# Attention values computed once per token and moved by DMA to their heads' partitions, in a one-core vision transformer layer

**Profiler page.** The page is one execution under the profiler, slowest core; times in us unless marked ns, Lnnn a source line. Parts: engine busy times, 40 slices in busy tenths (PEclk is TensorE's granted clock), DMA queues, the critical chain, the costliest instruction groups (busy, mean ns, idle before and its releaser), DMA issues.

```text
span 120.4 us, 2668 instructions
## 1 busy us (share of the span) xinstructions
PE 111.6 (93%) x943; PEld 105.3 (87%) x943; DVE 96.8 (80%) x243; ACT 70.8 (59%) x159; POOL 67.2 (56%) x70
## 2 busy tenths in 40 slices
PE   6989959999999999799899999999999999999930
PEld 2479959989999998689899999999999999999930
DVE  6649968978987758678958999996699999897661
ACT  4396656854666636975779566674445339824540
POOL 8797954993899868795051352342346553362300
PEclk9999999999999999999999999999999999999997
DMA  3999960006144543400000000016245300001002
GB/s 88 342 388 426 397 259 0 0 3 171 68 125 120 135 121 111 120 0 5 0 3 0 0 8 0 0 28 161 106 119 180 101 0 8 3 0 65 0 0 86
DMA packets 6061, 11.28 MB, mean 94 GB/s; under 512 B 712, under 2 KB 3232, under 8 KB 6048
## 3 DMA queue, kind: packets, MB, share of 16 engines
q1 hardware_dynamic: 6048, 11.12, 28.4%
HBM read 10.65 MB, written 0.47 MB: 92 GB/s over the span
## 4 chain that ended last, share of the span: by engine, by line
PE 75%; DMA 7%; ACT 4%; DVE 4%; SPq 4%; issue 2%; POOL 1%; DVEq 0%
PE bank L1203 26%; PE bank L1249 15%; PE bank L1065 7%; PE bank L1118 7%; DMA sel_raw<-sel 7%; PE bank L1102 5%; PE bank L1143 3%; SPq L334 2%; PE bank L1129 2%; PE bank L1097 2%; PE bank L1153 1%; ACT sel_sb L518 1%; PE bank L1226 1%; ACT L590 1%; PE bank L1165 1%
## 5 line engine op out<-in xcount | busy, mean ns | idle before, releaser
L449 POOL TENSOR_TENSOR hid_lo<-hid,hid_hi 128x256 fp32r<-128x256 f32 (+1 forms) x23 | 20.4, 894 | 29.2 <-ACT hid_hi L614 28.2
L419 POOL TENSOR_TENSOR experts_lo<-stage,experts_hi 128x704 fp32r<-128x704 f32 x12 | 20.1, 1682 | 5.8 <-ACT experts_hi L530 5.8
L600 ACT ACTIVATE silu<-bank,bg_scaled 128x256 f32<-128x256 f32 (+1 forms) x24 | 12.0, 501 | 10.3 <-PE bank L1203 10.2
L915 DVE SCALAR_TENSOR_TENSOR hid<-up,glu 128x256 f32<-128x256 f32 (+1 forms) x24 | 16.7, 695 | 0.9
L1249 PE MATMUL bank<-experts_hi,hid_lo 128*128 128x192 f32 (+1 forms) x60 | 16.2, 270 | 0.0
L1249 PE MATMUL bank<-experts_lo,hid_hi 128*128 128x192 f32 (+1 forms) x60 | 16.2, 269 | 0.0
L1249 PE MATMUL bank<-experts_hi,hid_hi 128*128 128x192 f32 (+1 forms) x60 | 16.1, 268 | 0.0
L614 ACT ACTIVATE hid_hi<-hid 128x256 fp32r<-128x256 f32 (+1 forms) x24 | 10.6, 447 | 9.1 <-DVE hid L915 8.2
L1203 PE MATMUL bank<-h_ahi,experts_hi 128*128 128x256 f32 (+1 forms) x48 | 15.0, 313 | 0.3 <-ACT silu L600 0.3
L888 DVE TENSOR_SCALAR up<-bank,bu 128x256 f32<-128x256 f32 (+1 forms) x24 | 12.5, 520 | 2.7 <-PE bank L1203 2.7
L1203 PE MATMUL bank<-h_bst,experts_lo 128*128 128x256 f32 (+1 forms) x48 | 14.3, 298 | 0.0
(11 more groups left out here) (168 smaller groups left out, 322.4 us busy)
## 6 DMA issues: line engine op xcount, KB each, us to landing
stage<-w_experts SPq DMA_DIRECT2D x12, 352.0 KB, 3.1
x_raw<-x_t SPq DMA_DIRECT2D x6, 296.0 KB, 5.2
spread<-route_dram SPq DMA_DIRECT2D x8, 168.0 KB, 3.6
sel_raw<-sel SPq DMA_DIRECT2D x1, 768.0 KB, 7.9
spread<-route_dram SPq DMA_DIRECT2D x8, 84.0 KB, 3.6
we_raw<-w_emb SPq DMA_DIRECT2D x1, 480.0 KB, 4.1
wqk_raw<-w_qk SPq DMA_DIRECT2D x1, 384.0 KB, 6.4
out<-result SPq DMA_DIRECT2D x2, 192.0 KB, 2.0
```

Source lines behind the costliest of these rows:

```text
L419: pool.tensor_tensor(experts_lo[:, lot, cols], stage[:, k % STAGES, :], experts_hi[:, lot, cols].bitcast(F32), ALU.subtract).then_inc(spli ...
L449: pool.tensor_tensor(hid_lo[:, r, 0:n], hid[:, r, 0:n], hid_hi[:, r, 0:n].bitcast(F32), ALU.subtract).then_inc(hid_lo_done, 1)
L600: act.activation(silu[:, u % RING, 0:n], bank[GATE_BANK[u % 2]][:, 0:n], ACT.Silu, bias=bg_scaled[:, t:t + 1], scale=ALPHA).then_inc(silu_ ...
L915: dve.scalar_tensor_tensor(out=hid[:, r, 0:n], in0=up[:, u % GU_RING, 0:n], scalar=1.0 - LIMIT, in1=glu[:, r, 0:n], op0=ALU.max, op1=ALU.m ...
```

**Timings so far.**

- median of 3 runs: 122.76 us (122.20 to 124.59)
- the profiled execution: own time, span: 122.19 us, 120.4 us
- TensorE (PE) busy: 93%
- VectorE (DVE), ScalarE (ACT), GpSimd (POOL) busy: 80%, 59%, 56%
- granted TensorE clock, mean of the span: 0.995 of full speed
- embedding, queries and keys: 0 to about 25 us
- attention pairs: about 25 to 54 us
- experts: about 60 to 115 us
- transfers of expert weights: 12 of 352 KB, median 3.1 us from issue to landing

**Task.**

```python
tok = einsum('bnd,de->bne', patches, W_emb) + b_emb            # 16 x 36 x 192
h = concatenate([cls, tok], axis=1) + pos                       # 16 x 37 x 192
q, k, v = (einsum('bnd,hdk->bhnk', h, W) + b for W, b in ...)   # 12 heads of 16
scores = where(causal, einsum('bhqk,bhsk->bhqs', q, k), -inf)
ctx = einsum('bhqs,bhsk->bhqk', softmax(scores / 4), v)
h = layernorm(h + flat(ctx) @ Wo + bo)
top, idx = top_k(h @ Wr + br, 2)                                # 8 experts
gate, up = split(minimum(h @ Wgu + bgu, 7.0)); up = maximum(up, -7.0)
down = ((up + 1) * gate * sigmoid(1.702 * gate)) @ Wd + bd
h = layernorm(h + sum(take(down, idx) * softmax(top)))
```

**Modification.** A matmul now gives the values of two images of a member (74 tokens) with the tokens on the partitions, for both members and all 192 columns; the columns of the value weights are reordered so that each of three heads of a group has a contiguous block. ScalarE evicts such a lot to `token_values`, and six transfers put each head's block on its 37 partitions of `values`. The other places of `values` are zeroed once, half by ScalarE, a quarter each by VectorE and GpSimd. The replication, the masked eviction and their waits go. In TensorE's order the turned probabilities and the contexts come one step later behind the scores (p-3 and p-4), and the rounding of the expert weights is placed anew on ScalarE and GpSimd. The weight operand of the context matmuls now steps through `values` by four elements.

```diff
@@ -54,6 +54,7 @@
 KEYS_ON_ACT = 2
+VLOTS = PAIRS // 2
 LOTS = 6
@@ -149,9 +150,9 @@
             keys = sb(att, "keys", [P, QG, PAIRS, QH, SEQ])
-            values = sb(att, "values", [KEYS, MEMBERS, PAIRS, VG, VW])
+            values = sb(att, "values", [KEYS, MEMBERS, PAIRS, VW * VG])
             queries = sb(att, "queries", [P, QG, PAIRS, PAIR_TOKENS])
-            rep = [sb(att, f"rep_{n}", [P, IMAGES, VH, SEQ], F32R) for n in ("ahi", "alo", "bst")]
+            token_values = sb(att, "token_values", [PAIR_TOKENS, VLOTS, MEMBERS, D])
             wv_hi = sb(att, "wv_hi", [P, 2, D], F32R)
@@ -208,7 +209,9 @@
         qk_ps, q_done, k_done, k_act_done = (sem(n) for n in ("qk_ps", "q_done", "k_done", "k_act_done"))
-        rep_done, v_ps, v_done = sem("rep_done"), sem("v_ps"), sem("v_done")
+        v_ps, v_done = sem("v_ps"), sem("v_done")
+        v_in = [sem(f"v_in{n}") for n in range(VLOTS)]
+        v_zero_act, v_zero_dve, v_zero_pool = sem("v_zero_act"), sem("v_zero_dve"), sem("v_zero_pool")
         scores_ps, top_done, shift_done, exp_done = (
@@ -285,7 +288,7 @@
         QK_BANK = (5, 6, 7, 4, 0, 1)
-        SCORES_BANK, VALUES_BANK, PROBS_BANK, CTX_BANK = (6, 7), (4, 2), 5, 3
+        SCORES_BANK, VALUES_BANK, PROBS_BANK, CTX_BANK = (6, 7), (2, 3, 4, 2), 5, 3
         Y_BANK = (0, 1, 7, 5, 3)
@@ -309,6 +312,7 @@
+        SPLIT_STEPS = (0, 2, 4)
         WARM_UP = 9
@@ -338,13 +342,38 @@
             sp.dma_start(sel_raw[:], sel).then_inc(sel_in, 16)
-            for k in range(PIECES):
+            def piece(k):
                 if k >= STAGES:
                     .then_inc(stage_in[k], 16)
-                if k == STAGES - 1:
-                    sp.dma_start(wo_sb[:], w_o).then_inc(wo_in, 16)
+            def scatter(n):
+                if n == 0:
+                    sp.wait_ge(v_zero_act, 1)
+                    sp.wait_ge(v_zero_dve, 1)
+                    sp.wait_ge(v_zero_pool, 1)
+                sp.wait_ge(v_done, n + 1)
+                for s in range(2):
+                    for v in range(VH):
+                        cols = slice(v * HD * VG, (v + 1) * HD * VG)
+                        sp.dma_start(values[v * SEQ:(v + 1) * SEQ, :, 2 * n + s, cols],
+                                     token_values[s * SEQ:(s + 1) * SEQ, n, :, cols]).then_inc(v_in[n], 16)
+            for k in range(STAGES):
+                piece(k)
+            sp.dma_start(wo_sb[:], w_o).then_inc(wo_in, 16)
+            piece(STAGES)
+            piece(STAGES + 1)
+            scatter(0)
+            scatter(1)
+            piece(STAGES + 2)
+            scatter(2)
+            piece(STAGES + 3)
+            scatter(3)
+            for k in range(STAGES + 4, PIECES):
+                piece(k)
@@ -400,13 +429,6 @@
                                        ALU.subtract).then_inc(wqk_lo_done, 1)
-            pool.wait_ge(h_hi_done, 4)
-            pool.wait_ge(h_lo_done, 4)
-            for dst, src in zip(rep, (h_ahi, h_alo, h_bst)):
-                view = src[:].bitcast(F32).rearrange("d (s k) -> d s k", s=IMAGES)
-                pool.tensor_scalar(dst[:], view.unsqueeze(2).broadcast_to([P, IMAGES, VH, SEQ]), 1.0, 1.0,
-                                   ALU.mult, ALU.mult).then_inc(rep_done, 1)
             pool.memset(ctx_t[:, :, TOKENS:PADDED], 0.0).then_inc(pool_zero, 1)
@@ -420,8 +442,11 @@
-            split_lo(0)
-            split_lo(1)
+            for k in range(3):
+                split_lo(k)
+            pool.memset(values[:, 1, PAIRS // 2:PAIRS, :], 0.0).then_inc(v_zero_pool, 1)
+            split_lo(3)
+            split_lo(4)
             for p in range(PAIRS):
@@ -433,12 +458,12 @@
                     ALU.mult).then_inc(probs_done, 1)
-                if p < PAIRS - 2:
-                    split_lo(p + 2)
-            for k in range(PAIRS, PIECES):
-                if k == PIECES - 1:
-                    pool.wait_ge(router, 5)
-                split_lo(k)
+                if p in SPLIT_STEPS:
+                    split_lo(5 + SPLIT_STEPS.index(p))
+            split_lo(8)
+            split_lo(9)
+            pool.wait_ge(router, 5)
+            split_lo(10)
@@ -453,6 +478,8 @@
                         hidden_lo(v)
+                    if v == 0:
+                        split_lo(PIECES - 1)
@@ -496,6 +523,9 @@
             act.activation(warm[:], eps[:], ACT.Exp).then_inc(warm_done, 1)
+            act.wait_ge(zeros_done, 1)
+            zeros = zeros_bf[0:KEYS, 0:VW * VG].unsqueeze(1).broadcast_to([KEYS, PAIRS, VW * VG])
+            act.activation(values[:, 0], zeros, ACT.Copy).then_inc(v_zero_act, 1)
             for c in range(CHUNKS):
@@ -531,8 +561,8 @@
             act.wait_ge(emb_done, 4)
-            split_hi_piece(0)
-            split_hi_piece(1)
+            for k in range(3):
+                split_hi_piece(k)
@@ -550,41 +580,50 @@
-            for p in range(PAIRS + 3):
+            def values_out(n):
+                act.wait_ge(v_ps, n + 1)
+                act.activation(token_values[:, n].rearrange("t m c -> t (m c)"),
+                               bank[VALUES_BANK[n]][0:PAIR_TOKENS, 0:MEMBERS * D], ACT.Copy).then_inc(v_done, 1)
+            values_out(0)
+            split_hi_piece(3)
+            split_hi_piece(4)
+            for p in range(PAIRS + 4):
                 if p < PAIRS:
                         .then_inc(exp_done, 1)
-                if 2 <= p < PAIRS + 2 and p != PAIRS:
-                    q = p - 2
+                if p < 3:
+                    values_out(p + 1)
+                if 3 <= p < PAIRS + 3 and p != PAIRS + 1:
+                    q = p - 3
                     act.wait_ge(probs_ps, q + 1)
                         .then_inc(probs_t_done, 1)
-                if p >= 3 and p != PAIRS:
-                    q = p - 3
+                if p >= 4 and p != PAIRS + 1:
+                    q = p - 4
                     act.wait_ge(ctx_ps, q + 1)
                                        bias=sm[:, COL["bv"][0] + c:COL["bv"][0] + c + 1]).then_inc(ctx_done, 1)
-                if p < PAIRS - 1:
-                    split_hi_piece(p + 2)
-                if p == PAIRS - 1:
+                if p in SPLIT_STEPS:
+                    split_hi_piece(5 + SPLIT_STEPS.index(p))
+                if p == PAIRS:
                     deviations(0)
-                if p == PAIRS:
+                if p == PAIRS + 1:
                     deviations(1)
-                    split_hi_piece(PIECES - 3)
-                if p == PAIRS + 1:
+                    split_hi_piece(8)
+                if p == PAIRS + 2:
                     h1_rounded(0)
                     deviations(2)
-            split_hi_piece(PIECES - 2)
+            split_hi_piece(9)
             deviations(3)
@@ -603,7 +642,7 @@
             gating(1)
-            split_hi_piece(PIECES - 1)
+            split_hi_piece(10)
@@ -637,6 +676,7 @@
                     h1_rounded(1)
+                    split_hi_piece(11)
                 if u == 8:
@@ -712,7 +752,7 @@
                     rests(n - 1)
-            dve.memset(values[:, :, :, :, VH * HD:VW], 0.0).then_inc(zero_fill, 1)
+            dve.memset(values[:, 1, 0:PAIRS // 2, :], 0.0).then_inc(v_zero_dve, 1)
             for g in range(QG):
@@ -722,18 +762,6 @@
                         .then_inc(k_done, 1)
-            def value_rows(p):
-                dve.wait_ge(v_ps, p + 1)
-                if p == 0:
-                    dve.wait_ge(zero_fill, 3)
-                src = bank[VALUES_BANK[p % 2]][0:KEYS, 0:MEMBERS * D].rearrange("k (s c) -> k s c", c=VH * HD)
-                keep = col("value_mask", KEYS).unsqueeze(1).broadcast_to([KEYS, MEMBERS * VG, VH * HD])
-                dst = values[:, :, p, :, 0:VH * HD]
-                dve.tensor_tensor(dst, src.rearrange("k (m g) c -> k m g c", m=MEMBERS),
-                                  keep.rearrange("k (m g) c -> k m g c", m=MEMBERS), ALU.mult)\
-                    .then_inc(v_done, 1)
@@ -790,16 +818,8 @@
             for p in range(PAIRS + 1):
-                if p == 0:
-                    value_rows(0)
                 pair_step(p)
-                if 1 <= p <= 2:
-                    value_rows(p)
-                if 2 <= p < PAIRS - 1:
-                    value_rows(p + 1)
-                if p == 6:
-                    norm_stats(0)
+            norm_stats(0)
             q = PAIRS - 2
@@ -1103,21 +1123,21 @@
-            def pair_values(p):
-                if p == 0:
-                    pe.wait_ge(rep_done, 3)
+            def token_rows(n):
+                if n == 0:
                     pe.wait_ge(wv_lo_done, 1)
-                    pe.wait_ge(q_done, 2 * QG - 2)
-                if p >= 2:
-                    pe.wait_ge(v_done, p - 1)
+                if n == 2:
+                    pe.wait_ge(q_done, 4)
+                if n == 3:
+                    pe.wait_ge(v_done, 1)
                 for m in range(MEMBERS):
```

(51 more changed lines are left out.)

**Effect.** The kernel now needs 17.9% more time.

| | before | after |
|---|---|---|
| median | 123.16 us (122.20 to 124.59, 4 runs) | 145.88 us (144.14 to 146.50, 4 runs) |
| ratio | | 1.179, 95% interval 1.165 to 1.193 |
| the profiled execution: own time, span | 122.19 us, 120.4 us | 145.40 us, 143.6 us |
| busy: TensorE, VectorE, ScalarE, GpSimd | 93%, 80%, 59%, 56% | 85%, 66%, 51%, 45% |
| granted TensorE clock, mean | 0.995 | 0.855 |

The change made the kernel 18% slower; 119.6 us was forecast.

The account below looks back on a forecast made before the run. TensorE was taken to set the attention's pace, with ScalarE limiting late steps; 3.9 us of values saved - 1.3 lost + 0.5 from the deeper pipeline = 3.1 us, giving 119.6 us, with 8 chances in 10 for 117.6 to 121.8.

Parts of the forecast that it names:

- The scatter has several microseconds before the first contexts need it: Value transfers before the attention's first contexts: slack about equal to the 3.1 us a larger weight transfer takes to land.
- the sum: Whole kernel: 3.9 us saved, minus 1.3 lost in late steps, plus 0.5 from the deeper pipeline, gives 3.1 us gain.
- That removes 3.9 us of TensorE work: Attention on TensorE: values in four lots of the same ten matmuls instead of eight, saving 4 x 0.97 = 3.9 us.
- Late steps settle near 2.35 us: Late attention steps: ScalarE's copies limit them to 2.35 us instead of 2.03, losing 0.32 us in some four steps, 1.3 us.
- the forecast 3.1 us: Whole kernel: the predicted net gain, 3.9 - 1.3 + 0.5 = 3.1 us.
- Passed on undiminished: After the attention: the 3.1 us gain reaches the kernel's end whole, since routing and experts follow the last projection as before.
- The forecast rival: Attention turns also wait on values or ScalarE copies behind exp: 3.5 us more, 123.2 us, no gain; within 2% given 0.28.

**Why the prediction was wrong.**

The main cause: the values' transfers held up the queue through which the expert weights are loaded. Each moves 37 partitions. They ran at 16 GB/s with a DMA share of 0.08, one engine of sixteen. Twelve of them took 12.9 us to issue; ScalarE stood still for 10.5 us for the weights behind them, and since its program has exp and the probability copies after the rounding of these weights, everyone else waited too. With all 24 transfers left out the kernel took 125.5 us instead of 144.8.

Counting the pieces, from runs that differ in one thing each:

| kernel | us | added |
|---|---|---|
| before | 122 to 123 | |
| the change without its transfers, and with the context weights side by side | 122.3 | 0 |
| the change without its transfers | 125.5 | the step in the weights: 3.2 |
| the whole change, unused matmuls in TensorE's two waits | 138.6 | the transfers and what waits for them: 13.1 |
| the whole change | 144.8 | the half clock after those waits: 6.2 |

The 13.1 us are close to what the unused matmuls measure: 11.65 + 3.02 = 14.7 us of TensorE's time fit into the waits, and the kernel without its transfers waits 1.7 us for probability copies itself.

Point by point:

- "The scatter has several microseconds before the first contexts need it" was the step that failed. On this ground the sum put the transfers at nothing. It took the landing of one larger transfer (3.1 us) as the measure, not the issue of 24 on one queue, and asked only who waits for the values, not what stands behind them. The issues measured 1.13 us each, 27 us in all. When the weights were issued ahead of the transfers, ScalarE's wait was gone but the time fell only to 137.4 us: the contexts now waited 2.6 us for values that landed late, and the clock was at half for 26 us from there on. No run moved the values on another queue, or with 32 rows and the weights ahead together.
- Why 1.13 us: with 32 of the 37 rows moved, 14% less, an issue took 0.60 us. The Trainium skill, "DMA: Bandwidth & Descriptors", section "Why a DMA increments its semaphore by 16 and not by 1", says that a transfer is shared out over the largest number of engines up to 16 that divides its slowest dimension on both sides. By that rule 37 rows get one engine and 32 rows sixteen; the traces agree for the one engine, with the share of 0.08, and show for 32 rows that it is several, with a share of up to 0.4; that it is all sixteen they do not show.
- The half clock was in no term of the sum. The granted clock fell from full to half in the first wait and stayed for about 40 us, in which scores took 1.48 us a pair instead of 0.76. Keeping TensorE busy with unused matmuls through both waits held the clock at 0.976 to 0.999 and made the kernel 6.2 us faster. With the weights issued first, a gap of 2.6 us came with the same fall. Whether the new order of the attention can lose the clock by itself stays open.
- "That removes 3.9 us of TensorE work" was right for the values and forgot the contexts. Their weights now step by four elements, their loads took 214 ns instead of 137 and a pair's contexts 1.08 us instead of 0.59: 8 x 0.49 = 3.9 us back on TensorE. The whole saving was spent there. The prediction held the contexts at 0.59 us without a row for a stepped load.
- The Trainium skill, "SBUF — State Buffer", section "Door 1: The DMA port swizzle", says that accesses which cross to a new line of 16 bytes each time pay a penalty. Four fp32 elements are 16 bytes; the runs agree in direction (137 to 214 ns), and show the size for a weight load. The same note counts four fp32 elements as a step that is still free; for a step of exactly four the measurement says that it is not.
- "Late steps settle near 2.35 us" was near: with neither the transfers nor the step in the weights, two steps of the pipeline took 5.0 us, and the first gate activation came at 57.45 us instead of 59.60, so 2.15 us of the forecast 3.1 us were there.
- "Passed on undiminished" failed. With neither the transfers nor the step in the weights, the kernel ended no sooner than the one before: from the first gate activation it took 62.7 us instead of 60.8. The traces point at the weight rounding that was moved into the expert part of GpSimd. GpSimd and VectorE in that kernel (start us, us):

```profile
65.12 1.87 POOL L437 TENSOR_TENSOR experts_lo<-stage,experts_hi 128x704 fp32r<-128x704 f32 x1
```

```profile
65.48 1.79 DVE L931 SCALAR_TENSOR_TENSOR hid<-up,glu 128x256 f32<-128x256 f32 x1
```

The same VectorE operation had taken 0.43 us one step earlier, and the chain that ended last goes through it, where the chain of the kernel before stays on TensorE. The loss falls in this one step. VectorE's eviction of `up` starts at 62.91 us, 2.1 us ahead of the kernel before (65.05), and the next one at 67.19, only 0.2 us ahead (67.41). Between them this operation took 1.37 us longer than in the kernel before, and the operation before it 0.55 us longer (0.98 instead of 0.43 us, beside another operation of GpSimd): 1.92 us, the whole loss. No run put that rounding back alone, so what slowed the two is read from the trace and not shown by experiment. In the whole change the loss was small beside the rest.

- The forecast rival (turns waiting 0.5 us more in each of seven steps, 123.2 us) had the right engine, ScalarE in its order, but took it to be late by its own work. It was late by a transfer, once by 10.5 us and once by 3.8 us.

**What to carry to other kernels.**

Before transfers are put on a shared queue, count their issues and ask on how many engines each can run, what stands behind them and which engine waits for that in order; here 24 small transfers of 18.5 KB cost more than the 3.9 us of matmuls they were to save. Choose the number of rows of a transfer so that it can be shared out, and keep a matmul's weights side by side in memory when the layout is rearranged for a transfer. Price a long wait of TensorE by the clock that it may lose too: look at the granted clock in the windows behind it.

**What the runs showed of the hardware that was not expected.**

- A transfer of 37 partitions in 74 pieces of 256 bytes took 1.13 us to issue once the queue was full, one of 32 partitions 0.60 us. The first three of 37 took 0.87, 0.63 and 0.63 us, so the price builds up in the queue.
- A VectorE operation on 128x256 with two inputs in SBUF took 1.79 us beside a GpSimd operation of 1.87 us, and 0.43 us one step earlier; what slowed it was read from the trace alone.
- A weight load of 111x64 fp32 took 137 ns side by side and 214 ns with a step of four elements, at full clock. At half clock the contexts took 1.11 us, at full clock 1.08 us: with the step their pace hardly depends on the clock.
- Gaps of TensorE of 2.6 us and 3.0 us were followed by half clock, which in the first case lasted for 24 us more, with TensorE busy for 21.8 of them.
